# A gated feed-forward layer behind a score-weighted residual, quantized, on one core: floors as extra columns, scores turned by TensorE, larger groups of small steps, new orders

**Profile.** The page is one execution under the profiler, slowest core; times in us unless marked ns, Lnnn a source line. Parts: engine busy times, 40 slices in busy tenths (PEclk is TensorE's granted clock), DMA queues, the critical chain, the costliest instruction groups (busy, mean ns, idle before and its releaser), DMA issues.

```text
span 169.3 us, 2504 instructions
## 1 busy us (share of the span) xinstructions
PE 146.1 (86%) x743; PEld 76.9 (45%) x743; DVE 127.5 (75%) x202; ACT 108.9 (64%) x180; POOL 118.3 (70%) x195
## 2 busy tenths in 40 slices
PE   0853963799765999999999999999999999999992
PEld 0712642557335355444444444454544444444440
DVE  0355999996399868999899899599728787587541
ACT  3087889995668827968988957387364535743430
POOL 3113997999998898999788796887973373528700
PEclk9999998558997599999999999999999999999999
DMA  5999999993417416461374245814546425541633
GB/s 131 320 393 369 387 385 414 370 389 133 87 32 143 85 31 127 74 147 31 97 147 85 84 92 136 207 33 85 129 83 147 76 75 107 125 85 44 169 124 124
DMA packets 44149, 26.67 MB, mean 158 GB/s; under 512 B 34663, under 2 KB 36712, under 8 KB 44136
## 3 DMA queue, kind: packets, MB, share of 16 engines
q1 hardware_dynamic: 44128, 26.52, 56.7%
q10 hardware_dynamic: 8, 0.00, 0.0%
HBM read 13.89 MB, written 4.19 MB: 107 GB/s over the span
## 4 chain that ended last, share of the span: by engine, by line
PE 68%; POOL 17%; DMA 6%; issue 4%; SPq 3%; DVE 1%; POOLq 0%; DVEq 0%
PE ps L1215 42%; PE ps L1249 22%; DMA hq<-in_ctx_dram 6%; POOL raw_room L473 3%; POOL raw L473 3%; POOL hqT L476 3%; POOL c_all L427 2%; SPq L276 2%; POOL xq L458 1%; POOL ln_r L412 1%; PE ps L1165 1%; PE ps L1164 1%; SPq L272 1%; PE ps L1154 1%; POOL rnorm L437 1%
## 5 line engine op out<-in xcount | busy, mean ns | idle before, releaser
L1215 PE MATMUL ps<-w1T,xqT 128*128 128x512 f16 (+1 forms) x192 | 42.5, 373 | 1.2 <-ACT raw_room L689 1.2
L1215 PE MATMUL ps<-w2T,xqT 128*128 128x512 f16 (+1 forms) x192 | 42.0, 370 | 0.0
L1249 PE MATMUL ps<-w3T,hqT 128*128 128x512 f16 x176 | 40.1, 379 | 0.0
L980 DVE SCALAR_TENSOR_TENSOR raw<-ps,deq,raw_room 128x1408 f32<-128x1408 f32 x16 | 26.9, 1683 | 15.8 <-PE ps L1215 15.6
L698 ACT ACTIVATE junk<-raw 128x1408 f16<-128x1408 f32 x16 | 22.0, 1375 | 23.1 <-DVE raw L980 23.1
L485 POOL TENSOR_SCALAR hq<-raw,h_scale 128x1408 f16<-128x1408 f32 x15 | 25.8, 1720 | 10.2 <-DVE h_scale L990 10.1
L1215 PEld LDWEIGHTS ps<-w1T,xqT 128*128 128x128 f16 x192 | 19.2, 101 | 23.0 <-issue 2.1
L1215 PEld LDWEIGHTS ps<-w2T,xqT 128*128 128x128 f16 x192 | 19.2, 100 | 21.7 <-issue 3.1
L689 ACT ACTIVATE raw_room<-ps,deq 128x1408 f32<-128x1408 f32 x16 | 22.8, 1426 | 6.9 <-PE ps L1215 6.9
L985 DVE TENSOR_REDUCE h_max<-raw 128x1 f32<-128x1408 f32 x16 | 25.8, 1614 | 0.3
L1249 PEld LDWEIGHTS ps<-w3T,hqT 128*128 128x128 f16 x176 | 17.2, 98 | 19.2
(11 more groups left out here) (97 smaller groups left out, 201.9 us busy)
## 6 DMA issues: line engine op xcount, KB each, us to landing
c_all<-in_x_dram SPq DMA_DIRECT2D x16, 256.0 KB, 9.7
out_dram<-out_ring SPq DMA_DIRECT2D x16, 256.0 KB, 2.0
raw<-in_L_ffn_w_dram SPq DMA_DIRECT2D x4, 704.0 KB, 11.7
raw_room<-in_L_ffn_w_dram SPq DMA_DIRECT2D x3, 768.0 KB, 7.9
raw<-in_L_ffn_w_dram SPq DMA_DIRECT2D x3, 768.0 KB, 11.0
...
```

The source lines that it names most:

```text
L980: v.scalar_tensor_tensor(out=hid[:, t % HS, :], in0=ps_up[:, 0:H], scalar=deq[:, 1, t:t + 1], in1=gate[:, t % GATES, :], op0=ALU.mult, op1 ...
L1215: last = m.matmul(bank[:, lo:hi], xqT[:, i % XT, k, :], wT[w][:, k, lo:hi], start=(k == 0), stop=(k == KD - 1))
L1249: last = m.matmul(ps_y[t % 2], hqT[:, t % HT, k, :], w3T[:, :, k, :], start=(k == 0), stop=(k == KH - 1))
```

**Starting point.**

- time, median of 3 runs (lowest to highest): 170.49 us (170.19 to 172.68)
- the profiled execution: time / span: 171.08 us / 169.3 us
- busy TensorE (matmul): 146.1 us, 86%
- busy VectorE: 127.5 us, 75%
- busy GpSimd: 118.3 us, 70%
- busy ScalarE: 108.9 us, 64%
- chain that ended last: PE 68%, POOL 17%, DMA 6%, issue 4%, SPq 3%, DVE 1%

**Task.**

```python
x = x + tanh(g_xattn) * xattn(ctx, layernorm(x), W, b)      # x: 4 x 512 x 512, ctx: 4 x 512 x 128
x = x + tanh(g_ffn) * ffn(layernorm(x), w1, w2, w3)         # w1, w2: 1408 x 512, w3: 512 x 1408

def xattn(x, adj, W, b):     # si[n] + sj[m] + b is the score of row n, column m
    si = einsum('bnd,d->bn', x, W[0, :D]); sj = einsum('bnd,d->bn', x, W[0, D:])
    return 0.6 * sigmoid(si[:, :, None] + sj[:, None, :] + b) + 0.4 * adj
def rmsnorm(x): return x * rsqrt(mean(x * x) + 1e-6)
def act_quant(x):
    scale = 127 / clip(max(abs(x)), 1e-5); return clip(round(x * scale), -128, 127) / scale
def weight_quant(w):
    scale = 1 / clip(mean(abs(w)), 1e-5); return clip(round(w * scale), -1, 1) / scale
def bitlinear(x, w): return act_quant(rmsnorm(x)) @ weight_quant(w).T
def ffn(x, w1, w2, w3):
    return bitlinear(silu(bitlinear(x, w1)) * bitlinear(x, w2), w3)
```

**Patch.**

- Rows of x and hidden rows get two extra columns, which hold the floor of the maximum and the epsilon of the mean square. The maximum and the square sum take them in, so the separate steps for floor and epsilon go.
- si and sj come from one product of two columns; sj is spread over the partitions by four turns of a broadcast column on TensorE, behind the halving on VectorE, where a product with a broadcast weight column did it before.
- The steps for slopes and means run over larger groups of tiles; one instruction makes the dequantization factors of gate and up (first tile excepted); the intercept is made from the tanh sums directly; powers of two are folded into the weight scales, whose factors for dequantization are made apart from them.
- Quantized w3 has a buffer of its own instead of the one of the turned hidden rows.
- The split of the weight sums, conversions, evacuations and affine steps over engines, and the orders of all engines and of the DMA queue, are new.

```diff
+    SGROUPS = [(0, 1), (1, 2), (2, 4), (4, 8), (8, 12), (12, 16)]
+    SGROUP = [n for n, (lo, hi) in enumerate(SGROUPS) for _ in range(lo, hi)]
+    MGROUPS = [(0, 4), (4, 8), (8, 12), (12, 16)]
+    MGROUP = [n for n, (lo, hi) in enumerate(MGROUPS) for _ in range(lo, hi)]
     HGROUP = [n for n, (lo, hi) in enumerate(HGROUPS) for _ in range(lo, hi)]
 
-    AFFINE_ACT = [6]
-    AFFINE_DVE = [1, 4, 7]
-
-    W3_FACTOR = HUGE / QMAX * HUGE
+    AFFINE_ACT = [0, 8]
+    AFFINE_DVE = [5]
+
+    W3_FACTOR = 1.0 / QMAX * HUGE
 
 
     PIECES = [[(0, 3), (3, 6), (6, 9), (9, 11)], [(0, 3), (3, 6), (6, 9), (9, 11)],
               [(0, 1), (1, 2), (2, 3), (3, 4)]]
-    ABS_ACT = [[(0, 0, 3), (1, 5, 6), (2, 6, 8), (3, 10, 11)], [(0, 0, 3), (1, 3, 6), (2, 6, 9), (3, 9, 11)], [(0, 0, 1), (1, 1, 2)]]
-    ABS_DVE = [[(1, 3, 5), (2, 8, 9), (3, 9, 10)], [], [(2, 2, 3), (3, 3, 4)]]
+    ABS_ACT = [[(0, 0, 3), (1, 3, 5), (1, 5, 6), (2, 8, 9), (3, 10, 11)], [(1, 3, 6), (2, 6, 9)], [(0, 0, 1), (2, 2, 3), (3, 3, 4)]]
+    ABS_DVE = [[(2, 6, 8), (3, 9, 10)], [(0, 0, 3), (3, 9, 11)], [(1, 1, 2)]]
     NABS = 8
     GROUPS = [(j, min(j + 2, KH)) for j in range(0, KH, 2)]
     NG = len(GROUPS)
-    CONV_DVE = [[2, 4], [0], [0]]
-    CONV_POOL = [[0, 1, 3, 5], [1, 2, 3, 4, 5], [1, 2, 3]]
-    OUT_DVE = [[2, 4], []]
-    OUT_ACT = [[0, 1, 3, 5], [0, 1, 2, 3, 4, 5]]
+    CONV_DVE = [[3, 5], [3, 4, 5], [0]]
+    CONV_POOL = [[0, 1, 2, 4], [0, 1, 2], [1, 2, 3]]
+    OUT_DVE = [[3, 5], [4, 5]]
+    OUT_ACT = [[0, 1, 2, 4], [0, 1, 2, 3]]
...
-        b_col = spread[:, 2:3]
-        wi_col = spread[:, 3:4]
-        wj_col = spread[:, 4:5]
+        w_cols = spread[:, 3:5]
+        b_quarter = sb("b_quarter", [P, 1])
...
-        si_half = sb("si_half", [P, T])
-        c_all = sb("c_all", [P, T, D])
+
+        s_half = sb("s_half", [P, T, 2])
+
+        c_all = sb("c_all", [P, T, D + 4])
         th_ring = sb("th_ring", [P, 4, D])
+        row = th_ring[0:1, 3, 0:2 * DC + 3]
...
-        raw2 = sb("raw2", [P, KH * D])
+        raw2 = sb("raw2", [P, KH * D + 4 * HS])
...
-        w3q = hqT[:, :, :, :].rearrange("p s k t -> p s (k t)")
+        w3q = sb("w3q", [P, KD, H], F16)
...
+        X_SQUARE = math.sqrt((1.0 + RMS_EPS) / D)
+        X_EPS = math.sqrt(RMS_EPS * LN_EPS) / X_SQUARE
+        H_SQUARE = math.sqrt(1.0 / H)
+        H_EPS = math.sqrt(RMS_EPS) / H_SQUARE
...
-                if t == 0:
-                    for r in range(KD):
-                        sp.wait_ge(w3_in[r], 16)
...
+            g.memset(c_all[:, :, D:D + 1], X_FLOOR)
+            g.memset(c_all[:, :, D + 1:D + 2], X_EPS).then_inc(consts, 1)
             link(g.memset(minus_half[:, :], -0.5))
 
-            def slopes_x(u):
-                lo, hi = UNITS[u]
+            def hidden_floors():
+
+                pool.wait_ge(wT_ps, 2 * NG)
+                g.memset(hid[:, :, H:H + 1], H_FLOOR)
+                g.memset(hid[:, :, H + 1:H + 2], H_EPS).then_inc(floors, 1)
+
+            def slopes_x(n):
+                lo, hi = SGROUPS[n]
...
+            def mean_x(n):
+                lo, hi = MGROUPS[n]
...
-                link(g.tensor_scalar(x1_ve[:, c], x1_sq[:, c], (1.0 + RMS_EPS) / D, RMS_EPS * LN_EPS, ALU.mult, ALU.add))
-                link(g.tensor_tensor(rnorm[:, c], x1_ve[:, c], minus_half[:, 0:hi - lo], ALU.pow))
-                g.tensor_tensor(x_step[:, c], x_top[:, c], rnorm[:, c], ALU.mult).then_inc(x_stepped, 1)
+                link(g.tensor_tensor(rnorm[:, c], x1_sq[:, c], minus_half[:, 0:hi - lo], ALU.pow))
+                g.tensor_tensor(x_step[:, 0, c], x_top[:, c], rnorm[:, c], ALU.mult).then_inc(x_stepped, 1)
...
+            def dequant_x(u):
+
+                lo, hi = UNITS[u]
+                pool.wait_ge(w_factored, 2)
+                pool.wait_ge(x_stepped, u + 1)
+                g.tensor_tensor(deq[:, :, lo:hi], x_step[:, :, lo:hi].broadcast_to([P, 2, hi - lo]),
+                                w_deq[:, :, :].broadcast_to([P, 2, hi - lo]), ALU.mult).then_inc(dequants, 1)
...
-                link(g.tensor_scalar(h_ms[:, c], h_sq[:, c], 1.0 / H, RMS_EPS, ALU.mult, ALU.add))
-                link(g.tensor_tensor(h_r[:, c], h_ms[:, c], minus_half[:, 0:hi - lo], ALU.pow))
+                    pool.wait_ge(w_factored, 3)
+                link(g.tensor_tensor(h_r[:, c], h_sq[:, c], minus_half[:, 0:hi - lo], ALU.pow))
...
-                s.activation(th_ring[:, i % 4, :], sj_wide[:, i // TB, :], ACT.Tanh, bias=si_half[:, i:i + 1],
-                             scale=0.5, accum_out=th_sum[:, i:i + 1]).then_inc(tanh_done, 1)
+                act.wait_ge(scores_sb, i // TB + 1)
+                s.activation(th_ring[:, i % 4, :], sj_wide[:, i // TB, :], ACT.Tanh, bias=s_half[:, i, 0:1],
+                             accum_out=th_sum[:, i:i + 1]).then_inc(tanh_done, 1)
 
             def square_x(i):
                 act.wait_ge(made, UNIT[i] + 1)
                 if i >= 2:
                     act.wait_ge(x_sq_done, i - 1)
-                s.activation(junk_x[:, i % 2, :], c_all[:, i, :], ACT.Square,
+                if i == 0:
+                    act.wait_ge(consts, 4)
+                s.activation(junk_x[:, i % 2, :], c_all[:, i, 0:D + 2], ACT.Square, scale=X_SQUARE,
                              accum_out=x1_sq[:, i:i + 1]).then_inc(x_sq_done, 1)
...
-                s.activation(junk[:, t % 2, 0:H], hid[:, t % HS, :], ACT.Square,
+                if t == 0:
+                    act.wait_ge(floors, 1)
+                s.activation(junk[:, t % 2, 0:H + 2], hid[:, t % HS, 0:H + 2], ACT.Square, scale=H_SQUARE,
                              accum_out=h_sq[:, t:t + 1]).then_inc(h_sq_done, 1)
...
-                dve.wait_ge(sj_ps, n + 1)
-                v.tensor_scalar(si_half[:, n * TB:(n + 1) * TB], ps_y[0][:, SI + n * TB:SI + (n + 1) * TB], b_col, 0.5,
-                                ALU.add, ALU.mult).then_inc(si_sb, 1)
+                dve.wait_ge(scores_ps, n + 1)
+                at = SCORES + 2 * TB * n
+                v.tensor_scalar(s_half[:, n * TB:(n + 1) * TB, :],
+                                ps_y[0][:, at:at + 2 * TB].rearrange("p (t u) -> p t u", u=2), 0.5, b_quarter[:, 0:1],
+                                ALU.mult, ALU.add).then_inc(scores_sb, 1)
...
-                dve.wait_ge(th_negs, u + 1)
-                dve.wait_ge(slopes, u + 1)
-                v.scalar_tensor_tensor(out=icept[:, c], in0=th_neg[:, c], scalar=t03[:, 0:1], in1=slope_mean[:, c],
-                                       op0=ALU.add, op1=ALU.subtract).then_inc(icepts, 1)
+                if u == 0:
+                    dve.wait_ge(t_ready, 1)
+                dve.wait_ge(tanh_done, hi)
+                dve.wait_ge(slopes, SGROUP[hi - 1] + 1)
+                v.scalar_tensor_tensor(out=icept[:, c], in0=th_sum[:, c], scalar=t03_neg[:, 0:1], in1=slope_mean[:, c],
+                                       op0=ALU.mult, op1=ALU.subtract).then_inc(icepts, 1)
...
-                v.tensor_reduce(out=x_max[:, lo:hi], in_=c_all[:, lo:hi, :], axis=AX_X, op=ALU.max,
-                                apply_absolute_value=True).then_inc(x_maxed, 1)
-                dve.wait_ge(x_maxed, u + 1)
-                v.tensor_scalar(x_top[:, lo:hi], x_max[:, lo:hi], X_FLOOR, None, ALU.max).then_inc(x_topped, 1)
+                v.tensor_reduce(out=x_top[:, lo:hi], in_=c_all[:, lo:hi, 0:D + 1], axis=AX_X, op=ALU.max,
+                                apply_absolute_value=True).then_inc(x_topped, 1)
...
-                link(v.tensor_scalar(w_step[:, c], w_tot[:, c], 1.0 / WCOUNT, QUANT_EPS, ALU.mult, ALU.max))
-                link(v.reciprocal(w_recip[:, c], w_step[:, c]))
+                link(v.tensor_scalar(w_step[:, c], w_tot[:, c], HUGE / WCOUNT, HUGE * QUANT_EPS, ALU.mult, ALU.max))
+                v.reciprocal(w_scale[:, c], w_step[:, c]).then_inc(w_scaled, 1)
+
+            def weight_factor(w):
+                dve.wait_ge(w_scaled, w + 1)
                 if w == 2:
-                    v.tensor_scalar(w3_deq[:, 0:1], w_step[:, 2:3], t_cols[:, 1:2], W3_FACTOR, ALU.mult, ALU.mult)
+                    v.tensor_scalar(w3_deq[:, 0:1], w_step[:, 2:3], t_cols[:, 1:2], W3_FACTOR, ALU.mult,
+                                    ALU.mult).then_inc(w_factored, 1)
                 else:
-                    v.tensor_scalar(w_deq[:, c], w_step[:, c], HUGE / QMAX, None, ALU.mult)
-                v.tensor_scalar(w_scale[:, c], w_recip[:, c], TINY, None, ALU.mult).then_inc(w_scaled, 1)
+                    v.tensor_scalar(w_deq[:, w, :], w_step[:, w:w + 1], 1.0 / QMAX, None, ALU.mult).then_inc(w_factored, 1)
...
-                v.tensor_reduce(out=h_max[:, t:t + 1], in_=hid[:, t % HS, :], axis=AX_X, op=ALU.max,
-                                apply_absolute_value=True).then_inc(h_maxed, 1)
-                dve.wait_ge(h_maxed, t + 1)
-                v.tensor_scalar(h_top[:, t:t + 1], h_max[:, t:t + 1], H_FLOOR, None, ALU.max).then_inc(h_topped, 1)
```

(160 more changed lines are left out.)

518 lines of the change are left out of this document (198 added, 320 removed).

**Effect.** Run time went down by 3.7%.

The kernel after takes 164.61 us (median; 164.02 to 165.35) against 170.79 us of the kernel before (four executions, with the three of the table above), a ratio of 0.9626 with a 95% interval of 0.9584 to 0.9667: 6.2 us less. The profiled execution has a span of 162.2 us against 169.3 us.

The account below looks back on a forecast made before the run. The prediction took TensorE as the bound from about 63 us, with the gain ahead of it, where the chain runs over GpSimd: 12 us ideally, 5 given back, so 7 us saved and 163.5 us, range 158.5 to 168.5.

Parts of the forecast that it names:

- TensorE bound from 63 us on, gain only ahead of it: Second half, about 63 us to the last matmul at 166 us: TensorE alone is the bound, nothing there is removed.
- w1's scale about 2 us earlier: Head: weight sum no longer behind the second context block's turn, fewer small steps; w1's scale comes about 2 us earlier.
- GpSimd's shorter list lets up(0) start at 40.5 us, hidden(0) end at 45, up(1) at 48 and gate(2) at 51: 12 us: Head: less GpSimd work ahead of quantized tiles 2 and 3; gate(2) ends near 51 us instead of 63, 12 us ideally.
- the 6 us said: Head: GpSimd's list ahead of quantized tiles 2 and 3 was claimed to get about 6 us shorter.
- The conversions of w2 that went to VectorE: Head: two w2 conversions (4.14 us for three) leave GpSimd's list or move behind quantized tiles 2 and 3.
- idle time there: Head: VectorE takes about 4 us more work ahead of hidden(0), but was claimed to have had idle time there.
- the ideal case: Head: gate(2) ends near 51 us instead of 63, a gain of 12 us before anything is given back.
- Five of the 12 us given back because VectorE starves TensorE later: Product stage: VectorE must keep up, put-off work and slower TensorE clock may bring new waits; 5 us given back.
- Only 0.15 us for each floor step, so hardly a term: VectorE, 70 to 80 us: only 0.15 us for each floor step, and three affines, leave its list.
- Spread products into turns, about 1 us less at each block: Scores on TensorE: two spread products become four small turns, about 1 us less at each block.
- The other side, VectorE as the chain in the head and later: VectorE becomes the head's chain and starves TensorE later: all gain lost, some 3 us more, 173.5 us; slower by over 2%, 0.06.

**Why the prediction came out where it did.**

**The main cause.** The 6.2 us (170.79 to 164.61 us) come from the stage ahead of the first last product. That product starts at 60.71 us instead of 67.77, and from there TensorE runs 98.18 us without a wait in both kernels. The largest part is the new orders with the new split over the engines: with the small steps and the scores of before they gave 3.3 us (2.4 to 4.2). The removed small steps gave 1.6 us by the ratio in the old orders, 0.9 us by the medians; in the new orders, floors and epsilons put back cost 1.6 us by the ratios. The scores that are turned instead of multiplied are worth 1.4 to 1.7 us in the new orders. By the ratios the three add up to 6.6 of 6.5 us, by the medians to 5.5 of 6.7 us, each with an uncertainty of near 1 us; so no run shows a part that would appear only with all of them.

In the traces the last wait of TensorE for another engine ends at 47.35 us instead of 51.95. It was the wait for the quantized tile 2 and is now that of gate(1), the gate product of tile 1, for the silu of tile 0. Behind it the first last product follows in 13.4 us instead of 15.8, as scores and up(1) no longer run at TensorE's lower clock.

**TensorE bound from 63 us on, gain only ahead of it.** Right. The span fell by 7.1 us, the start of the first last product by 7.06 us.

**w1's scale about 2 us earlier.** Right: it was ready near 15.2 us instead of 17.7. The weight sum on TensorE no longer stands behind a transfer, and by it VectorE's first step came 2.3 us earlier; fewer small steps gave the other 0.2 us. But GpSimd's first conversion started only 1.5 us earlier (16.30 against 17.82 us), since the slope of tile 1 stood ahead of it.

**GpSimd's shorter list lets up(0) start at 40.5 us, hidden(0) end at 45, up(1) at 48 and gate(2) at 51: 12 us.** Here the prediction was wrong. Measured were 43.4, 49.1, 52.9 and 55.5 us: 7.3 us at the end of gate(2). The shorter list came, and by more than the 6 us said: GpSimd quantized tile 2 at 39.13 us instead of 51.06. But the wait for tile 2 was then no longer the last one, and four things are missing from the sum or wrong in it:

- The silu of tile 0 has no term. Its factor, made by GpSimd, stands in the new order behind the quantization of tiles 2 and 3 and two w3 conversions of 3.56 us: made at 45.35 us where the kernel before made it at 28.40. The silu ended at 47.29 us, hidden(0) and gate(1) need it, and gate(1) started at 47.35 us. With the floor and epsilon steps put back, silu and gate(1) moved together, to 49.24 and 49.30 us; with w2's split of before they stood at 48.27 and 48.33 us, and in a second profile of the unchanged kernel after at 48.10 and 48.16 us. What a factor made earlier would give is not shown: no run moved it alone.
- The conversions of w2 that went to VectorE were taken as a relief. With them back on GpSimd the kernel took 164.88 us against 164.77: no difference. VectorE's conversion takes 0.83 us in the kernel before, beside small steps of GpSimd, but 1.74 and 1.91 us beside GpSimd's conversions, and GpSimd's three took 5.12 us instead of 4.14. The Trainium skill, "SBUF — State Buffer", section "Who interferes with whom", says that VectorE in a two-port mode, or with two inputs in SBUF beside a GpSimd instruction that reads SBUF, contends with GpSimd for one pair of ports, and that whichever comes first keeps it for the whole instruction while the other waits. The traces agree: the same instruction is up to 1.1 us longer beside GpSimd.
- VectorE was said to have idle time there. It had none where the work was put: in the kernel before it is busy 3.95 and 3.90 of 4 us in the stretches from 30 to 38 us, in the kernel after 4.00 and 4.00 us, and GpSimd waited 1.77 us for its maximum ahead of tile 2. With two of VectorE's sums cut short, 2.5 us less work, the kernel took 1.7 us less by the medians: the silu of tile 0 ended 1.8 us earlier, while up(0) started only 0.7 us earlier, since GpSimd's conversions then came last. The two engines' lists are near each other there, and taking work off one alone gives only a part.
- TensorE's clock was left out of the ideal case. up(0) ran 3.44 us, mostly at the lower of its two clocks, instead of 2.54. The granted clock fell between 34 and 38 us, behind a stretch of 4 us in which TensorE was busy 1.78 us in pieces between waits, and was 0.60 in the mean of 42 to 46 us. Alone this cost nothing that shows, as gate(1) waited for the silu of tile 0 anyway: with the floor and epsilon steps put back up(0) ran 2.62 us, and TensorE then idled 1.51 us ahead of gate(1). The Trainium skill, "TensorE: Matmul & The Clock Gate", Part 1, says that the throttled state is the default and activity releases it; the trace agrees in the direction.

**Five of the 12 us given back because VectorE starves TensorE later.** Wrong in its place: TensorE waits nowhere in the product stage of the kernel after, and in the first 40 us of it VectorE is busy 34.98 us, where it was 37.16. The 5 us were missing already in the head. Two errors of about the same size, the head's gain too large and the later loss too large, gave 163.5 us, and that this is within 1.1 us of the measured 164.61 us is luck. The worry had some truth: with the floor and epsilon steps put back, VectorE was busy 37.83 us in those 40 us, and the product stage took 99.11 us instead of 98.18, with a wait of 0.62 us for turned hidden rows. So the stage has little slack; that the lighter lists are what keeps it fed fits these numbers, but the steps on VectorE and on GpSimd were not put back one without the other.

**Only 0.15 us for each floor step, so hardly a term.** Too small. Put back together with GpSimd's steps for the epsilons, they cost 1.6 us by the ratios (2.1 us by the medians), about half of it ahead of the first last product (1.1 us later) and half behind it.

**Spread products into turns, about 1 us less at each block.** Nearly right: in all, the products were busy 7.3 us and the turns 3.9 us, 0.85 us a block, and with the products back the kernel took 1.4 us more by the medians, less than the 3.4 us of busy time. The last two blocks lie where TensorE is dense, and there the products took 1.5 us more, the delay of the first last product. For the first two blocks TensorE waits anyway, 2.8 us in all for the scores ahead of the turns; that this is why they gave nothing is argued, not shown.

**The other side, VectorE as the chain in the head and later.** Half of it came true: VectorE has 13% of the chain after, 1% before, nearly all ahead of the first last product. It cost a part of the gain, not the gain.

**Why one reorder did not do it.** In the kernel before, tiles 2 and 3 were put first on GpSimd and VectorE. gate(2) started 6.0 us earlier, and the time fell by 0.5%: TensorE then waited 4.8 us for hidden(1), the turned tile 3 and the turned hidden(0). With four more places changed it took 172.18 us, since ScalarE idled 7.5 us at a tanh that stands ahead of silu(2) in its list. Of the orders that were run only the full set gave more than 1 us: 3.3 us with the small steps and scores of before. Which of its moves are needed is not shown.
